# aw and the bias rows spread by products of high and low parts, x loaded from two queues, in the head of a graph layer's kernel

## The chip, the cores and the metric

The kernel runs on one core of a Trainium2 chip. The metric is the device time of one execution in microseconds (us), as the median of several runs. TensorE is called PE in the profile (PEld is its weight load), VectorE DVE, ScalarE ACT, GpSimd POOL and SyncE SP.

## The reference

A graph layer with two hops, a residual and a layer norm, over 16 batches of 512 nodes with 256 features, in float32:

```python
Xw = X @ Wv + bv
sj = Xw @ aw[:d, 0]
si = Xw @ aw[d:, 0]
e = leaky_relu(sj[:, None, :] + si[:, :, None] + ab[0], negative_slope=0.2)
alpha_matrix = A * exp(e)
transition = alpha_matrix / (sum(alpha_matrix, axis=-1, keepdims=True) + 1e-12)
for k in range(3):
    H = H + Xk @ Wk[k] + bk[k]
    Xk = einsum('bij,bjd->bid', transition, Xk)
out = layernorm(X + relu(H))
```

Wv is 256x256, bv 256, aw 512x1, ab one number, Wk 3x256x256 and bk 3x256.

## The kernel before, in words

The scores need only X times two columns, Wv aw[:d] and Wv aw[d:]. The kernel folds these columns out of Wv and aw once, in its head, and puts them beside Wk[0]: one weight tile `w_raw` holds Wk[2], Wk[1] (columns 0 to WA = 512), Wk[0] (256 columns) and the two folded columns. Full precision is made of two float32r parts, a rounded high part and the rest as the low part, and three products (high high, high low, low high; `split_product`, L380 to L382).

Per batch, with 128 nodes in a tile and four tiles:
- `features_b` (258 columns) gives X Wk[0] and the two score columns; VectorE adds `bias_row` and keeps it as `xw0` (`keep_xw0`, L706). `bias_row` holds the sum of the three bk rows and, in the column of sj, the scalar bv.(aw[:d] + aw[d:]) + ab.
- `features_a` (512 columns) gives X Wk[2] and X Wk[1].
- adj is transposed by VectorE in blocks of 32 (`turn_adj`, L695), multiplied with the exponential of the scores (`make_alpha`, L728) and split (ACT, VectorE and POOL, L575, L733, L931).
- `hop1` and `hop2` multiply with the transposed matrix; then come the residual and the norm.

Each engine has one queue, written out by hand. The head, which the change touches, stands ahead of the loop over the batches:
- SP issues the loads: four quarters of x of batch 0 in its natural layout (`x_res`), Wv, Wk[0], Wk[2], Wk[1], adj of batch 0, x of batch 1, and then the next ones. All DMAs of ACT (aw, bv, ab) come ahead of its table load; POOL issues bk behind its first memset.
- TensorE runs warm-ups (512 columns of zeros, `WARM_UPS` = 6, 4 and 3 in three groups) around `spread_aw` (aw on all partitions, one float32 product against ones, L461), `turn_natural` (eight transposes of x of batch 0, L409) and `sum_bias` (bk rows summed, L466, and bv spread, L468). It then waits for the split folded columns, and runs `features_b`, `spread_si` (L419) and `features_a` of batch 0, with the turn of x of batch 1 behind the second tile. `begin_hop1` follows: `features_b` of batch 1 and the first hop of batch 0, interleaved.
- ACT copies `aw_row` (L640), makes the high parts of x (L545), of Wk[0] (L645), of the folded columns (L647), copies `bv_row` and the bias sum (L649, L650) and makes the high part of Wk[2] and Wk[1] in one piece (L652).
- VectorE forms the four dots of Wv and `aw_row` (L858), the low parts of x (L701) and of the folded columns (L865), then two dots of bv and `aw_row` (L870) and two adds for the scalar, then keeps `xw0` and turns adj.
- POOL makes the identity and, once their high parts are there, the low parts of Wk[0] (L1005) and of Wk[2] and Wk[1] (L1008).

## Time and profile before

| | us |
|---|---|
| median of 3 runs | 342.45 |
| lowest and highest | 341.86, 346.32 |
| the profiled execution, its own time | 345.22 |
| the profiled execution, its span | 343.4 |

The profile holds one execution. The chain of waits follows the work that ended last back from the end, by the engine or instruction that released each step. A timeline lists an engine's instructions by time; a time to landing runs from a DMA's issue to the arrival of its last byte. Matmuls are pipelined, so that a row's duration is longer than the step from one to the next; a merged row (x6) gives the time of the group. The loop over the batches begins at about 33 us, with `begin_hop1` from 25 us on.

### The profile page before, as it was taken

What the parts mean: (1) busy time and instruction counts of PE and PEld (TensorE: products, weight loads), DVE (VectorE), ACT (ScalarE), POOL (GpSimd) and SP (SyncE); (2) the same over time, 40 slices, a digit from 0 to 9 for tenths busy, and PEclk for the clock granted to TensorE, in tenths of its full rate; (3) what the DMA queues carried; (4) which work ended last, traced back from release to release, by engine and by line L of the source; (5) the groups of instructions that cost most, each with busy time, mean ns of one, the idle gap of its engine ahead of it and who ended that gap; (6) DMA issues with size and microseconds to landing.
All of it is one profiled execution on the core that took longest, in us unless ns stands there. A gap on an engine that the chain in (4) does not pass through costs nothing.

```text
span 343.4 us, 6868 instructions
## 1 busy us (share of the span) xinstructions
PE 334.5 (97%) x2351; PEld 311.2 (91%) x2351; DVE 273.7 (80%) x689; ACT 256.7 (75%) x603; POOL 246.4 (72%) x280
## 2 busy tenths in 40 slices
PE   8999999999999999999999999999999999999992
PEld 4879898998989999898999989899998989999992
DVE  1588899697987979798797979889797967777675
ACT  2485948779696896969789696969869695979741
POOL 2436795978779596877959697786959774686822
PEclk9999999999999999999999999999999999999997
DMA  6999946887768487776848678784737563322204
GB/s 185 188 185 181 175 105 122 127 178 124 169 136 145 132 144 168 122 183 131 156 125 144 158 122 193 132 156 125 141 87 124 148 122 99 90 61 67 60 4 122
DMA packets 85162, 45.83 MB, mean 133 GB/s; under 512 B 33411, under 2 KB 83335, under 8 KB 85128
## 3 DMA queue, kind: packets, MB, share of 16 engines
q1 hardware_dynamic: 84628, 45.13, 64.9%
q8 instruction: 18, 0.29, 0.4%
q10 hardware_dynamic: 468, 0.27, 0.3%
q14 instruction: 16, 0.13, 0.2%
q0 software_dynamic: 32, 0.00, 0.0%
HBM read 36.97 MB, written 8.42 MB: 132 GB/s over the span
## 4 chain that ended last, share of the span: by engine, by line
PE 95%; DVE 3%; issue 0%; POOLq 0%; POOL 0%; DVEq 0%
PE feat_ps L380 13%; PE feat_ps L382 13%; PE feat_ps L381 13%; PE hop_ps L434 9%; PE hop_ps L436 9%; PE hop_ps L435 9%; PE hop_ps L451 8%; PE hop_ps L454 8%; PE hop_ps L450 8%; PE feat_ps L476 2%; PE hop_ps L409 1%; PE si_ps L461 1%; DVE h L758 1%; DVE y L768 0%; PE si_ps L419 0%; DVE stats L775 0%
## 5 line engine op out<-in xcount | busy, mean ns | idle before, releaser
L931 POOL TENSOR_TENSOR alpha_low<-expo,alpha_high 128x512 fp32r<-128x512 f32 x64 | 85.6, 1361 | 8.5 <-DVE alpha_high L733 8.5
L380 PE MATMUL feat_ps<-w_high,xt_high 128*128 128x512 f32 (+1 forms) x256 | 87.5, 342 | 0.5 <-DVE xw L706 0.4
L382 PE MATMUL feat_ps<-w_high,xt_low 128*128 128x512 f32 (+1 forms) x256 | 87.2, 341 | 0.0
L381 PE MATMUL feat_ps<-w_low,xt_high 128*128 128x512 f32 (+1 forms) x256 | 87.2, 341 | 0.0
L434 PE MATMUL hop_ps<-g_high,alpha_high 128*128 128x258 f32 x256 | 72.7, 284 | 0.0
L918 POOL TENSOR_TENSOR g_low<-g,g_high 128x256 fp32r<-128x256 f32 x60 | 51.9, 866 | 28.8 <-ACT g_high L581 28.6
L436 PE MATMUL hop_ps<-g_high,alpha_low 128*128 128x258 f32 x256 | 72.4, 283 | 0.0
L435 PE MATMUL hop_ps<-g_low,alpha_high 128*128 128x256 f32 x256 | 72.0, 281 | 0.0
L451 PE MATMUL hop_ps<-g_high,alpha_low 128*128 128x256 f32 x240 | 67.1, 279 | 0.0
L454 PE MATMUL hop_ps<-g_low,alpha_high 128*128 128x256 f32 x240 | 67.1, 279 | 0.0
L450 PE MATMUL hop_ps<-g_high,alpha_high 128*128 128x256 f32 x240 | 66.9, 279 | 0.0
L768 DVE SCALAR_TENSOR_TENSOR y<-h,x_res 128x256 f32<-128x256 f32 x64 | 57.8, 903 | 3.8
L586 ACT ACTIVATE squares<-y,total 128x256 f32<-128x256 f32 x60 | 30.6, 509 | 38.6 <-DVE y L768 37.6
L380 PEld LDWEIGHTS feat_ps<-w_high,xt_high 128*128 128x128 f32 x256 | 48.7, 190 | 6.3 <-DVE xw L706 0.6
L382 PEld LDWEIGHTS feat_ps<-w_high,xt_low 128*128 128x128 f32 x256 | 48.8, 191 | 5.8
L381 PEld LDWEIGHTS feat_ps<-w_low,xt_high 128*128 128x128 f32 x256 | 48.8, 191 | 5.3
L720 DVE TENSOR_TENSOR g_low<-feat_ps,g_high 128x256 fp32r<-128x256 f32 x64 | 26.5, 417 | 30.8 <-ACT xw L551 29.0
L435 PEld LDWEIGHTS hop_ps<-g_low,alpha_high 128*128 128x128 f32 x256 | 48.6, 190 | 0.0
L434 PEld LDWEIGHTS hop_ps<-g_high,alpha_high 128*128 128x128 f32 x256 | 48.4, 189 | 0.1
L436 PEld LDWEIGHTS hop_ps<-g_high,alpha_low 128*128 128x128 f32 x256 | 48.4, 189 | 0.0
L451 PEld LDWEIGHTS hop_ps<-g_high,alpha_low 128*128 128x128 f32 x240 | 45.1, 188 | 0.8
L450 PEld LDWEIGHTS hop_ps<-g_high,alpha_high 128*128 128x128 f32 x240 | 45.0, 188 | 0.7
(88 smaller groups left out, 684.7 us busy)
## 6 DMA issues: line engine op xcount, KB each, us to landing
a_blk<-in_adj_dram SPq DMA_DIRECT2D x64, 256.0 KB, 5.3
x_res<-in_x_dram SPq DMA_DIRECT2D x64, 128.0 KB, 2.7
out_dram<-y SPq DMA_DIRECT2D x60, 128.0 KB, 3.0
x_blk<-in_x_dram SPq DMA_DIRECT2D x56, 128.0 KB, 4.3
si_row<-si_nodes SPq DMA_DIRECT2D x13, 256.0 KB, 3.6
w_raw<-in_L_gnn_Wk_dram SPq DMA_DIRECT2D x3, 256.0 KB, 4.2
wv_sb<-in_L_gnn_Wv_dram SPq DMA_DIRECT2D x1, 256.0 KB, 3.5
out_dram<-y SPq DMA_DIRECT2D x4, 64.0 KB, 1.8
```

The lines of the kernel that those rows point to most:

```text
L380: pe.matmul(ps, xh, w_high[:, dt, c0:c1], start=(dt == 0), stop=False)
L381: pe.matmul(ps, xh, w_low[:, dt, c0:c1], start=False, stop=False)
L382: mm = pe.matmul(ps, xl, w_high[:, dt, c0:c1], start=False, stop=(dt == DT - 1))
L434: pe.matmul(ps[:, 0:D + 2], ah, g2_high[:, j, :], start=(j == 0), stop=False)
L435: pe.matmul(ps[:, 0:D], ah, g2_low[:, j, :], start=False, stop=False)
L436: mm = pe.matmul(ps[:, 0:D + 2], al, g2_high[:, j, :], start=False, stop=(j == NT - 1))
L450: pe.matmul(ps, ah, g1_high[:, j, :], start=(j == 0), stop=False)
L451: pe.matmul(ps, al, g1_high[:, j, :], start=False, stop=False)
L454: mm = pe.matmul(ps, ah, g1_low[:, j, :], start=False, stop=(j == NT - 1))
L768: dve.scalar_tensor_tensor(out=y[:, b.slot, t, :], in0=h[:, t % 2, :], scalar=0.0, in1=x_res[:, b.slot, t, :], op0=ALU.max, op1=ALU.add, a ...
L918: pool.tensor_tensor(g1_low[:, t, :], g1[:, t, :], g1_high[:, t, :].bitcast(F32), ALU.subtract).then_inc(g1_split, 1)
L931: pool.tensor_tensor(alpha_low[:, n.slot, j, :], expo[:, j, :], alpha_high[:, n.slot, j, :].bitcast(F32), ALU.subtract).then_inc(alpha_spl ...
```

## The change

- aw is loaded as two halves on one partition and split there by VectorE; two float32r products spread the high and the low part and add up in PSUM, in place of one float32 product.
- The three bk rows get two more columns, zeroed first. The scalar bv.(aw[:d] + aw[d:]) is one dot on one partition, written to row 0 of the sj column, and ab is loaded by POOL's queue into row 1 of it. ACT makes the high part of these rows, POOL the low part, and two float32r products sum all 258 columns over all partitions. bv is no longer spread, and the two dots and two adds on VectorE are gone.
- The first two quarters of x of batch 0 are issued by SP, the other two by ACT in place of ab.
- The warm-ups are 5 ahead of `spread_aw` and 5 behind `sum_bias`; none stands between `spread_aw` and the turn.
- ACT alternates the high parts of x and of Wk[0]; the split of Wk[2] and Wk[1] is done in two halves, the low part of the first by VectorE ahead of `keep_xw0`, of the second by POOL.

In the diff the list of semaphores is left out.

```diff
--- before.py
+++ after.py
@@ -12,7 +12,7 @@
 SLOPE = 0.2
 SUM_EPS = 1e-12
 VAR_EPS = 1e-5
-WARM_UPS = (6, 4, 3)
+WARM_UPS = (5, 5)
 
 
 Batch = namedtuple("Batch", "at pair slot")
@@ -101,15 +101,17 @@
         w_high = sb("w_high", [P, DT, WA + WB], F32R)
         w_low = sb("w_low", [P, DT, WA + WB], F32R)
         wv_sb = sb("wv_sb", [P, DT, D])
-        aw_sb = sb("aw_sb", [1, 2 * D])
+        aw_sb = sb("aw_sb", [1, 2, D])
+        aw_high = sb("aw_high", [1, 2, D], F32R)
+        aw_low = sb("aw_low", [1, 2, D], F32R)
         aw_row = sb("aw_row", [P, 2, D])
-        bv_sb = sb("bv_sb", [1, D])
-        bv_row = sb("bv_row", [P, D])
-        bk_rows = sb("bk_rows", [HOPS, D])
-        ones = sb("ones", [HOPS, P])
-        ab_col = sb("ab_col", [P, 1])
+        bv_sb = sb("bv_sb", [1, 1, D])
+        bias_rows = sb("bias_rows", [HOPS, WB])
+        bias_high = sb("bias_high", [HOPS, WB], F32R)
+        bias_low = sb("bias_low", [HOPS, WB], F32R)
+        ones = sb("ones", [HOPS, P], F32R)
+        bv_scratch = sb("bv_scratch", [1, 2, D])
         scratch = sb("scratch", [P, D])
-        dots = sb("dots", [P, 4])
         bias_row = sb("bias_row", [P, WB])
 
 
...
@@ -229,8 +234,7 @@
         wk_d = Wk.rearrange("k (p t) e -> k p t e", t=DT)
         wv_d = Wv.rearrange("(p t) e -> p t e", t=DT)
 
-        bias_ps = hop_ps[:, 2, 0:D]
-        bv_ps = hop_ps[:, 2, D:2 * D]
+        bias_ps = hop_ps[:, 2, 0:WB]
         aw_ps = si_ps[:, :]
         warm_ps = feat_ps[:, NT - 1, :]
 
@@ -292,8 +296,8 @@
                 for q in range(NQ):
                     sp.dma_start(a_blk[q * Q:(q + 1) * Q, n.slot], a_d[n.at, q]).then_inc(a_loaded[n.slot], 16)
 
-            def load_res(n):
-                for q in range(NQ):
+            def load_res(n, quarters=range(NQ)):
+                for q in quarters:
                     sp.dma_start(x_res[q * Q:(q + 1) * Q, n.slot], res_d[n.at, q]).then_inc(res_loaded[n.slot], 16)
 
             def next_x(m):
@@ -330,7 +334,7 @@
                     sp.dma_start(out_d[b.at, q], y[q * Q:(q + 1) * Q, b.slot]).then_inc(stored[b.slot], 16)
 
 
-            load_res(FIRST)
+            load_res(FIRST, range(NQ // 2))
             sp.dma_start(wv_sb[:, :, :], wv_d).then_inc(wv_loaded, 16)
             sp.dma_start(w_raw[:, :, WA:WA + D], wk_d[0]).then_inc(w0_loaded, 16)
             for c, k in enumerate((2, 1)):
@@ -375,6 +379,8 @@
                         pe.wait_ge(xt_split, DT * n.at + dt + 1)
                         if n == FIRST and c0 == WA:
                             pe.wait_ge(w0_split, dt + 1)
+                        if n == FIRST and c0 == 0:
+                            pe.wait_ge(wa_split[dt], 1)
                     xh = xt_high[:, slot3(n), dt, t * P:(t + 1) * P]
                     xl = xt_low[:, slot3(n), dt, t * P:(t + 1) * P]
                     pe.matmul(ps, xh, w_high[:, dt, c0:c1], start=(dt == 0), stop=False)
@@ -456,16 +462,20 @@
                     mm.then_inc(hop2_done, 1)
 
             def spread_aw():
-                pe.wait_ge(bias_ones_made, 1)
-                pe.wait_ge(aw_loaded, 16)
-                pe.matmul(aw_ps, ones[0:1, :], aw_sb[:, :], start=True, stop=True).then_inc(aw_spread, 1)
+
+                pe.wait_ge(ones_set, 1)
+                pe.wait_ge(aw_high_made, 1)
+                pe.matmul(aw_ps, ones[0:1, :], aw_high[:, :, :].rearrange("o h e -> o (h e)"), start=True, stop=False)
+                pe.wait_ge(aw_split, 1)
+                pe.matmul(aw_ps, ones[0:1, :], aw_low[:, :, :].rearrange("o h e -> o (h e)"),
+                          start=False, stop=True).then_inc(aw_spread, 1)
 
             def sum_bias():
 
-                pe.wait_ge(bk_loaded, 16)
-                pe.matmul(bias_ps, ones[:, :], bk_rows[:, :], start=True, stop=True)
-                pe.wait_ge(bv_loaded, 16)
-                pe.matmul(bv_ps, ones[0:1, :], bv_sb[:, :], start=True, stop=True).then_inc(bias_summed, 1)
+                pe.wait_ge(bias_high_made, 1)
+                pe.matmul(bias_ps, ones[:, :], bias_high[:, :], start=True, stop=False)
+                pe.wait_ge(bias_split, 1)
+                pe.matmul(bias_ps, ones[:, :], bias_low[:, :], start=False, stop=True).then_inc(bias_summed, 1)
 
             def warm_up(products):
 
@@ -510,16 +520,14 @@
 
             warm_up(WARM_UPS[0])
             spread_aw()
-            warm_up(WARM_UPS[1])
             pe.wait_ge(ident_made, 1)
             turn_natural(FIRST)
             sum_bias()
-            warm_up(WARM_UPS[2])
+            warm_up(WARM_UPS[1])
             pe.wait_ge(folded_split, 1)
             for t in range(NT):
                 features_b(FIRST, t)
             spread_si(FIRST)
-            pe.wait_ge(wa_split, 1)
             for t in range(NT):
                 features_a(FIRST, t)
                 if t == 1:
@@ -632,24 +640,28 @@
                         deviate(b, t)
 
 
-            act.dma_start(aw_sb[:, :], aw.rearrange("e o -> o e")).then_inc(aw_loaded, 16)
-            act.dma_start(bv_sb[:, :], bv.rearrange("(o e) -> o e", o=1)).then_inc(bv_loaded, 16)
-            act.dma_start(ab_col[:, :], ab.partition_broadcast(P)).then_inc(ab_loaded, 16)
+            act.dma_start(aw_sb[:, :, :], aw.rearrange("(h e) o -> o h e", h=2)).then_inc(aw_loaded, 16)
+            act.dma_start(bv_sb[:, :, :], bv.rearrange("(o h e) -> o h e", o=1, h=1)).then_inc(bv_loaded, 16)
+            for q in range(NQ // 2, NQ):
+                act.dma_start(x_res[q * Q:(q + 1) * Q, FIRST.slot], res_d[FIRST.at, q]).then_inc(res_loaded[FIRST.slot], 16)
             act.preload_act_table(ACT.Exp)
             act.wait_ge(aw_spread, 1)
             act.copy(aw_row[:, :, :].rearrange("p m e -> p (m e)"), aw_ps).then_inc(aw_kept, 1)
-            high_x(FIRST, 0)
-            high_x(FIRST, 1)
-            act.wait_ge(w0_loaded, 16)
+            act.wait_ge(bk_loaded, 16)
+            act.wait_ge(ab_loaded, 16)
+            act.wait_ge(bias_dot_made, 1)
+            act.copy(bias_high[:, :], bias_rows[:, :]).then_inc(bias_high_made, 1)
             for dt in range(DT):
+                high_x(FIRST, dt)
+                act.wait_ge(w0_loaded, 16)
                 act.copy(w_high[:, dt, WA:WA + D], w_raw[:, dt, WA:WA + D]).then_inc(w0_high_made, 1)
             act.wait_ge(dots_made, 2 * DT)
             act.copy(w_high[:, :, WA + D:], w_raw[:, :, WA + D:]).then_inc(folded_high_made, 1)
             act.wait_ge(bias_summed, 1)
-            act.copy(bv_row[:, :], bv_ps).then_inc(bv_kept, 1)
-            act.copy(bias_row[:, 0:D], bias_ps).then_inc(bias_sum_kept, 1)
+            act.copy(bias_row[:, :], bias_ps).then_inc(bias_sum_kept, 1)
             act.wait_ge(wa_loaded, 2 * 16)
-            act.copy(w_high[:, :, 0:WA], w_raw[:, :, 0:WA]).then_inc(wa_high_made, 1)
+            for dt in range(DT):
+                act.copy(w_high[:, dt, 0:WA], w_raw[:, dt, 0:WA]).then_inc(wa_high_made, 1)
             leaky(FIRST, 0)
             exponential(FIRST, 0)
             leaky(FIRST, 1)
@@ -848,8 +860,18 @@
                                       moments[:, LAST.slot, t, 0:1], inv_std[:, LAST.slot, t:t + 1],
                                       ALU.subtract, ALU.mult).then_inc(last_normalised, 1)
 
-            dve.memset(ones[:, :], 1.0).then_inc(bias_ones_made, 1)
-            dve.memset(bias_row[:, SI:WB], 0.0)
+            dve.memset(bias_rows[:, D:WB], 0.0).then_inc(bias_zeroed, 1)
+            dve.memset(ones[:, :].bitcast(F32), 1.0).then_inc(ones_set, 1)
+            dve.wait_ge(aw_loaded, 16)
+            dve.tensor_copy(aw_high[:, :, :], aw_sb[:, :, :]).then_inc(aw_high_made, 1)
+            dve.wait_ge(aw_high_made, 1)
+            dve.tensor_tensor(aw_low[:, :, :], aw_sb[:, :, :], aw_high[:, :, :].bitcast(F32),
+                              ALU.subtract).then_inc(aw_split, 1)
+            dve.wait_ge(bias_zeroed, 1)
+            dve.wait_ge(bv_loaded, 16)
+            dve.tensor_tensor_reduce(bv_scratch[:, :, :], bv_sb[:, :, :].to_broadcast([1, 2, D]), aw_sb[:, :, :],
+                                     1.0, 0.0, ALU.mult, ALU.add,
+                                     bias_rows[0:1, SJ:SJ + 1]).then_inc(bias_dot_made, 1)
 
             dve.wait_ge(wv_loaded, 16)
             dve.wait_ge(aw_kept, 1)
@@ -860,22 +882,13 @@
                                              w_raw[:, dt, column:column + 1]).then_inc(dots_made, 1)
                     dve.wait_ge(dots_made, half * DT + dt + 1)
             low_x(FIRST, 0)
-            low_x(FIRST, 1)
             dve.wait_ge(folded_high_made, 1)
             dve.tensor_tensor(w_low[:, :, WA + D:], w_raw[:, :, WA + D:], w_high[:, :, WA + D:].bitcast(F32),
                               ALU.subtract).then_inc(folded_split, 1)
-
-            dve.wait_ge(bv_kept, 1)
-            for half in range(2):
-                dve.tensor_tensor_reduce(scratch[:, :], bv_row[:, :], aw_row[:, half, :],
-                                         1.0, 0.0, ALU.mult, ALU.add,
-                                         dots[:, half:half + 1]).then_inc(bias_dots_made, 1)
-                dve.wait_ge(bias_dots_made, half + 1)
-            dve.tensor_tensor(dots[:, 2:3], dots[:, 0:1], dots[:, 1:2], ALU.add).then_inc(bias_dots_made, 1)
-            dve.wait_ge(bias_dots_made, 3)
-            dve.wait_ge(ab_loaded, 16)
-            dve.tensor_tensor(bias_row[:, SJ:SJ + 1], dots[:, 2:3], ab_col[:, :], ALU.add).then_inc(bias_made, 1)
-            dve.wait_ge(bias_made, 1)
+            low_x(FIRST, 1)
+            dve.wait_ge(wa_high_made, 1)
+            dve.tensor_tensor(w_low[:, 0, 0:WA], w_raw[:, 0, 0:WA], w_high[:, 0, 0:WA].bitcast(F32),
+                              ALU.subtract).then_inc(wa_split[0], 1)
             dve.wait_ge(bias_sum_kept, 1)
             for t in range(NT):
                 keep_xw0(FIRST, t)
@@ -988,7 +1001,9 @@
                     inverse_std(b, 1, slice(EARLY, NT))
 
             pool.memset(warm[:, :].bitcast(F32), 0.0).then_inc(warm_made, 1)
-            pool.dma_start(bk_rows[:, :], bk).then_inc(bk_loaded, 16)
+            pool.dma_start(bias_rows[:, 0:D], bk).then_inc(bk_loaded, 16)
+            pool.wait_ge(bias_zeroed, 1)
+            pool.dma_start(bias_rows[1:2, SJ:SJ + 1], ab.rearrange("(o e) -> o e", o=1)).then_inc(ab_loaded, 16)
             pool.memset(ident[:, :], 0.0).then_inc(ident_zeroed, 1)
             pool.wait_ge(ident_zeroed, 1)
             pool.affine_select(out=ident[:, :], in_=ident[:, :], compare_op=ALU.not_equal, fill=1.0,
@@ -1000,13 +1015,16 @@
             pool.memset(mean_square[:, :], 1.0 / D ** 3)
             pool.memset(var_eps[:, :], VAR_EPS)
 
+            pool.wait_ge(bias_high_made, 1)
+            pool.tensor_tensor(bias_low[:, :], bias_rows[:, :], bias_high[:, :].bitcast(F32),
+                               ALU.subtract).then_inc(bias_split, 1)
             for dt in range(DT):
                 pool.wait_ge(w0_high_made, dt + 1)
                 pool.tensor_tensor(w_low[:, dt, WA:WA + D], w_raw[:, dt, WA:WA + D],
                                    w_high[:, dt, WA:WA + D].bitcast(F32), ALU.subtract).then_inc(w0_split, 1)
-            pool.wait_ge(wa_high_made, 1)
-            pool.tensor_tensor(w_low[:, :, 0:WA], w_raw[:, :, 0:WA], w_high[:, :, 0:WA].bitcast(F32),
-                               ALU.subtract).then_inc(wa_split, 1)
+            pool.wait_ge(wa_high_made, DT)
+            pool.tensor_tensor(w_low[:, 1, 0:WA], w_raw[:, 1, 0:WA], w_high[:, 1, 0:WA].bitcast(F32),
+                               ALU.subtract).then_inc(wa_split[1], 1)
             for j in range(NT):
                 low_alpha(FIRST, j)
             low_x(THIRD, 0)
```

## Rows read from the trace of the kernel before

**Rows 1.** The page, part 4: shares of the chain that ended last, by engine.
```profile
PE 95%; DVE 3%; issue 0%; POOLq 0%; POOL 0%; DVEq 0%
```

**Rows 2.** Stretches: busy of PE, PEld, DVE, ACT, POOL; granted clock, DMA share, GB/s.
```profile
2.50:5.00 2.50, 2.50 (x6) 1.33 (x5) 0.00 (x0) 0.81 (x1) 0.51 (x7) 1.00 0.79 211
...
10.00:15.00 5.00, 5.00 (x15) 3.87 (x16) 2.83 (x10) 2.88 (x7) 2.74 (x3) 1.00 1.21 181
```

**Rows 3.** Timeline of PE in the head: start, duration, instructions.
```profile
1.32 2.93 PE L476 MATMUL feat_ps<-warm 128*128 128x512 f32 x6 [1.32 <-POOL warm L990]
4.18 2.07 PE L461 MATMUL si_ps<-aw_sb,ones 1*128 1x512 f32 x2
6.18 2.08 PE L476 MATMUL feat_ps<-warm 128*128 128x512 f32 x4
8.05 1.91 PE L409 MATMUL hop_ps<-ident,x_res 128*128 128x128 f32 x8
...
10.91 1.05 PE L468 MATMUL hop_ps<-bv_sb,ones 1*128 1x256 f32 x2
11.89 1.65 PE L476 MATMUL feat_ps<-warm 128*128 128x512 f32 x3
```

**Rows 4.** Chain of waits from 13.5 to 25.5: start, duration, piece.
```profile
13.54 0.21 PE feat_ps L380
...
15.66 0.12 PE feat_ps L381
...
17.36 0.44 DVE xw L706
...
18.49 0.24 PE feat_ps L380
...
24.80 0.24 PE feat_ps L382
25.14 0.36 PE feat_ps L380
```

**Rows 5.** Timelines of DVE, ACT and POOL, columns as in rows 3.
```profile
7.03 0.43 DVE L858 CUSTOM_DVE_ANT_0 scratch<-wv_sb,aw_row 128x256 f32<-128x256 f32 x1 [6.03 <-ACT aw_row L640]
...
9.83 1.47 DVE L701 TENSOR_TENSOR xt_low<-hop_ps,xt_high 128x512 fp32r<-128x512 f32 x2 [0.97 <-ACT xt_high L545]
...
17.70 1.29 DVE L695 STREAM_TRANSPOSE at<-a_blk 128x512 f32<-128x512 f32 x2
19.98 0.69 DVE L728 TENSOR_TENSOR expo<-at,expo 128x512 f32<-128x512 f32 x1 [0.99 <-ACT expo L571]
20.71 0.43 DVE L733 CAST alpha_high<-expo 128x512 fp32r<-128x512 f32 x1
...
6.29 0.59 ACT L640 COPY aw_row<-si_ps 128x512 f32<-128x512 f32 x1 [2.98 <-PE si_ps L461]
...
12.53 1.06 ACT L652 CAST w_high<-w_raw 128x1024 fp32r<-128x1024 f32 x1
...
10.97 1.41 POOL L1005 TENSOR_TENSOR w_low<-w_raw,w_high 128x256 fp32r<-128x256 f32 x2 [7.96 <-ACT w_high L645]
```

**Rows 6.** DMAs: SP's issues by time; issues from narrow windows, median us to landing last.
```profile
2.17 0.43 SPq L297 DMA_DIRECT2D x_res<-in_x_dram  x1
...
6.95 1.87 SPq L293 DMA_DIRECT2D a_blk<-in_adj_dram  x1
...
12.32 0.43 SPq L297 DMA_DIRECT2D x_res<-in_x_dram  x1
...
x_res<-in_x_dram SPq DMA_DIRECT2D x1, 128.0 KB, 2.6
...
x_res<-in_x_dram SPq DMA_DIRECT2D x1, 128.0 KB, 3.3
...
x_res<-in_x_dram SPq DMA_DIRECT2D x1, 128.0 KB, 6.6
...
a_blk<-in_adj_dram SPq DMA_DIRECT2D x1, 256.0 KB, 9.9
...
bk_rows<-in_L_gnn_bk_dram POOLq DMA_DIRECT2D x1, 3.0 KB, 3.1
```

More of the change, by code:

```diff
@@ L161, in gnn_resnorm @@
         dots_made = sem("dots_made")
-        bias_ones_made = sem("bias_ones_made")
+        ones_set = sem("ones_set")
+        aw_high_made = sem("aw_high_made")
+        aw_split = sem("aw_split")
         aw_spread = sem("aw_spread")
@@ L166, in gnn_resnorm @@
         bias_sum_kept = sem("bias_sum_kept")
-        bv_kept = sem("bv_kept")
-        bias_dots_made = sem("bias_dots_made")
-        bias_made = sem("bias_made")
+        bias_zeroed = sem("bias_zeroed")
+        bias_dot_made = sem("bias_dot_made")
+        bias_high_made = sem("bias_high_made")
+        bias_split = sem("bias_split")
         w0_high_made = sem("w0_high_made")
@@ L174, in gnn_resnorm @@
         wa_high_made = sem("wa_high_made")
-        wa_split = sem("wa_split")
+        wa_split = [sem(f"wa_split{dt}") for dt in range(DT)]
         natural_turned = sem("natural_turned")
```

## The prediction

> **What bounds the kernel now.** I read the page's chain of waits first: TensorE holds 95% of it [rows 1], so a change is worth only what it takes out of TensorE's own order of work, or out of the few waits in it. The edits touch nothing after the head, so I went to TensorE's timeline there. It runs six warm-ups, the product that spreads aw (two passes, 2.07 us), four warm-ups, eight transposes (1.91), the bias products (from the turn's end at 9.96 to 11.9, so 2.0), three warm-ups, and then `features_b` of batch 0 at 13.54. No other engine has a piece in the chain before 17.36 [rows 3, 4]: the inputs of `features_b` were ready and the three warm-ups, not a wait, hold its start. What the reader is to see: the head is bounded by TensorE's queue, at a low clock. The granted clock stands as 1.00 in these stretches [rows 2], but the warm-ups of 512 columns take 0.43 us apiece and a product of 258 columns 0.21, which is 1.2 GHz. At 15.66 the step of 258 columns falls to 0.12 (2.4 GHz), behind three warm-ups and nine products of features [rows 3, 4].
>
> Then I looked for what comes next if the head gets shorter. VectorE starts to turn adj of batch 0 at 17.70. From there to 25.14, where `features_b` of batch 1 starts and needs what VectorE made last, it stands idle only 0.99, for ACT's exponential [rows 5]. TensorE gets there at 25.04 [rows 4]: the two queues meet within 0.1 us. And the last quarter of that adj was issued at 6.95 and took 9.9, so it landed at 16.85, only 0.85 before its use. The last quarter of x of batch 1 landed at 12.32 + 6.6 = 18.9 and is turned behind the twelfth product of `features_a`, near 21.2 [rows 6]. The DMA engines are full there, share 1.21 [rows 2]. So three things stand close together: TensorE's queue, VectorE's queue behind adj, and the loads.
>
> **The change part by part.** I lay out the new head from these rows.
>
> *aw.* Before, it was used at 4.18 without a wait. It is issued at 0.75; the first x quarter lands 2.6 after issue and bk 3.1 [rows 6]. So it lands between 3.35 and 4.1; I take 3.6. New on VectorE are the high copy and the low part of 512 elements on one partition, of which there is no row. On 128 partitions the same lengths take 0.43 and 0.69 [rows 5]; I take these as the upper bound and the value, since the rows' times go with the elements of a row, and 0.1 each as the lower bound. aw_low stands at 4.8. TensorE's two new products are 0.43 each where the old passes took 2.07; with five warm-ups in front instead of six they wait for aw, and the second ends near 5.4 (before 6.25). ACT's copy (0.59) gives `aw_row` at 6.05 instead of 6.88 [rows 5].
>
> *The scalar.* One dot of 512 elements (0.5 to 0.85, from 0.43 for 256; I take 0.75) runs on VectorE from 4.8 to 5.55, while it would wait for ACT anyway. Without that cover it costs its 0.75. The two dots and two adds that it replaces ran under the three warm-ups and were hidden too. ab's DMA is now issued by POOL behind bk's, between 2.0 and 2.8, and lands by 5.1 to 5.9 at bk's 3.1. Behind it on POOL waits `ident`, made near 3.6 and needed at 5.4: hidden. ACT now waits for bk, ab and the dot in front of `high_x`; when its copy ends at 6.05 all three are there. `bias_high` takes it to 6.45 (0.37 for such a length), POOL's low part 0.7 more [rows 5], to 7.2.
>
> *x from two queues, the turn moved.* SP issues two x quarters less, so all behind them on SP's queue (wv, the weights, adj, x of batch 1) is issued 0.9 earlier, two issues of 0.43 to 0.47. The last x quarter was issued at 2.17 and landed 3.3 later, at 5.5 [rows 6]; ACT issues its last near 2.05, so 5.4. ACT's table load comes 0.5 later, where ACT stood idle 2.98 [rows 5]. The turn starts at 5.4 instead of 8.05 and ends at 7.3; the bias products take 2 x 0.22, to 7.75; five warm-ups of 0.43 end at 9.9.
>
> *What must be ready then.* ACT: `high_x` 0 to 7.05, w0 to 7.4, `high_x` 1 to 7.95, w0 to 8.3, folded to 8.5. VectorE: four dots at 0.47 from 6.1 to 8.0 (wv, issued 0.9 earlier, is there), `low_x` 0 (half of 1.47) to 8.75, folded to 9.15, `low_x` 1 to 9.9, needed only by the fourth product. So `features_b` starts at 9.95, 3.6 earlier: 1.2 for aw's products, 1.55 for the bias, 1.3 for three warm-ups, less 0.45 of waiting for aw. All three queues arrive within 0.8 of each other; any one may slip by 0.5 and cost no more than that.
>
> *The clock.* Nine of the 24 products ran at the low clock; with five warm-ups in front instead of three I take nine again (bounds: none and all 24, 0.1 each). Then everything up to `features_a` moves with it: 18.49 - 3.6 = 14.9. In front of it VectorE's new subtraction for WA's weights (0.69) sits before four `keep_xw0` at 0.36. ACT found those weights at 12.53 without waiting [rows 5], so they land by then, or by 11.6 with the issues earlier: 11.6 + 0.6 + 0.7 + 1.45 = 14.35, hidden; at the bound of 12.5 `features_a` starts at 16.0.
>
> *What is late next.* TensorE alone would reach batch 1's `features_b` at 14.9 + (25.04 - 18.49) = 21.45, plus 0.3 because x of batch 1 lands at 18.0 and is wanted at 17.7: 21.75. But VectorE can't turn adj before it lands, 16.85 - 0.9 = 15.95, though it is free at 14.4. From there its work is 25.14 - 17.70 - 0.99 = 6.45, so 22.4. Adj now ends last, and the gain at that point is 25.14 - 22.4 = 2.75 of the 3.6 made in the head. Behind it the same queues run in the same order and nothing in the chain is a load, so I move the rest as a block.
>
> Against the one profiled execution: span 343.4, own time 345.22, so 340.65 and 342.45 after. The median shown is 342.45, 2.8 under its profiled execution; taking 2.75 from it gives 339.7.
>
> No row of before has two large queues at once, so what they do to each other is bounded by nothing and by x's own 128 KB issues, 0.43 to 0.47 for each quarter: x at 5.4 to 6.4, and with the later turn 22.4 to 22.75. A rule of the Trainium skill speaks against the two queues: DMA: Bandwidth & Descriptors, "Queues, rings and completion order", says that an engine serves the queue rows that hold work in turn, a packet at a time, so ACT's x would share with SP's wv; no run shown has such a pair.
>
> **Rivals.**
> 1. *The whole head gain comes through*: adj lands by 15.2. For: TensorE is 0.65 ahead of VectorE in the sum above, so it needs no more. Against: the full DMA engines. Gain 3.4: 339.05.
> 2. *The loads don't move.* Adj still lands at 16.85, because the engines are full and the issues don't decide. Then 16.85 + 6.45 = 23.3, gain 1.85: 340.6. Against: before 5 us the engines were busy 0.79 [rows 2], so earlier issues find room. The late weights above (16.0 + 6.55 = 22.55) and a shared queue (22.75) lie between this and the forecast.
> 3. *The clock rises later.* All of `features_b` runs slowly: 9.95 + 5.2, `features_a` at 16.45, batch 1 at 23.1: gain 2.0. Each us of `features_a` at 1.2 GHz costs 0.5 more; a rise at 18.7 leaves 0.9: 341.55.
> 4. *Slower, at the same place.* TensorE's warm-ups are three fewer and it now waits for aw before 5.4; if the rise comes after 20.5 the whole gain is gone, and at 23 the time is 343.7. For: before, 14 us of busy TensorE passed at the low clock. Against: behind the last warm-ups stand the same products as before, and sooner.
> That the change does nothing because warm-ups bind again is no rival of its own: they do bind at 9.9, but earlier by 3.6.
>
> **How the numbers follow.** Forecast 0.45, its own range 338.9 to 340.3; rival 1 0.17; rival 2 0.15; rival 3 0.15; rival 4 0.08. The range of 338.4 to 342.0 takes in rivals 1 and 2 and most of 3; outside it lie rival 4, the late end of rival 3, and the scatter of the runs (the lowest of three was 0.6 under the median) on the low side. A difference of 2% is 6.8 us, about what a measurement of this kernel can tell from no change. The largest gain that the rows allow is about 4, the largest loss of rival 4 a few us: faster by over 2% gets 0.01, slower 0.01, within 0.98.
>
> **What would show it.** Two aw products of 0.43 ending near 5.4; the turn at 5.4; `features_b` at 9.9; the 258-column step falling to 0.12 between 11 and 13.5; VectorE idle 1 to 1.5 before its first adj turn near 15.9; TensorE idle 0.3 to 0.7 before batch 1's `features_b` at 22.4; from 25 on every row 2.75 earlier. If x lands after 6.4, if ACT sits on ab, or if the rest doesn't move as a block, the sum is wrong.

## The result and the profile after

| | kernel before | changed kernel |
|---|---|---|
| median of 15 runs, us | 344.38 | 342.19 |
| lowest and highest | 341.86, 346.35 | 341.5, 343.47 |
| profiled execution, own time and span | 345.22, 343.4 | 342.19, 340.4 |

The ratio is 0.9936, 95% interval 0.9912 to 0.9961: the kernel is faster by 2.2 us (1.3 to 3.0). The forecast was 339.7 with a range of 338.4 to 342.0, so the median lies 0.2 above the range. The forecast gain was 2.75. With twelve more runs the kernel before has a median of 344.38, not the 342.45 of its first three.

TensorE's timeline of the head of the changed kernel answers to [rows 3]:

```profile
1.32 2.50 PE L486 MATMUL feat_ps<-warm 128*128 128x512 f32 x5 [1.32 <-POOL warm L1003]
3.75 0.79 PE L468 MATMUL si_ps<-aw_high,ones 1*128 1x512 f32 x1
4.35 0.62 PE L470 MATMUL si_ps<-aw_low,ones 1*128 1x512 f32 x1
6.52 1.95 PE L415 MATMUL hop_ps<-ident,x_res 128*128 128x128 f32 x8 [1.55 <-DMA x_res<-in_x_dram]
8.40 0.58 PE L476 MATMUL hop_ps<-bias_high,ones 3*128 3x258 f32 x1
8.78 0.41 PE L478 MATMUL hop_ps<-bias_low,ones 3*128 3x258 f32 x1
9.12 2.50 PE L486 MATMUL feat_ps<-warm 128*128 128x512 f32 x5
11.43 0.42 PE L386 MATMUL feat_ps<-w_high,xt_high 128*128 128x258 f32 x1
...
12.50 0.32 PE L388 MATMUL feat_ps<-w_high,xt_low 128*128 128x258 f32 x1
12.66 0.28 PE L386 MATMUL feat_ps<-w_high,xt_high 128*128 128x258 f32 x1
```

The split products are shorter than the old ones, but not as short as I meant them to be. The two of aw take 1.22 from 3.75 to 4.97, against 0.86 in the forecast and 2.07 before, and aw is spread by 4.97 instead of 6.25. The two of the bias rows take 0.72 from 8.40 to 9.12, against 0.45 and 2.0. But then TensorE stands still 1.55 for x, which no row of before has. The chain of waits names the load (start, duration, piece), and further down it has the start of batch 1's `features_b`, as in [rows 4]:

```profile
2.01 4.37 DMA x_res<-in_x_dram
6.38 0.14 issue
6.52 0.46 PE hop_ps L415
...
22.44 0.23 PE feat_ps L388
22.67 0.12 issue
22.79 0.36 PE feat_ps L386
```

The last quarter of x, issued by ACT at 2.01, took 4.37 to land, where SP's at 2.17 took 3.3 [rows 6]. `features_b` of batch 0 starts at 11.43 instead of 13.34, that of batch 1 at 22.79 instead of 25.14: 2.35 at the point where the forecast said 2.75. VectorE's and ACT's timelines, as in [rows 5]:

```profile
2.41 0.41 DVE L866 CAST aw_high<-aw_sb 1x512 fp32r<-1x512 f32 x1 [1.38 <-DMA aw_sb<-in_L_gnn_aw_dram]
2.86 0.68 DVE L868 TENSOR_TENSOR aw_low<-aw_sb,aw_high 1x512 fp32r<-1x512 f32 x1
3.47 0.76 DVE L872 CUSTOM_DVE_ANT_0 bv_scratch<-bv_sb,aw_sb 1x512 f32<-1x512 f32 x1
...
15.01 0.43 DVE L718 TENSOR_TENSOR xw<-feat_ps,bias_row 128x258 f32<-128x258 f32 x1 [0.29 <-PE feat_ps L388]
15.36 1.29 DVE L707 STREAM_TRANSPOSE at<-a_blk 128x512 f32<-128x512 f32 x2
...
5.01 0.58 ACT L649 COPY aw_row<-si_ps 128x512 f32<-128x512 f32 x1 [1.23 <-PE si_ps L470]
5.80 0.41 ACT L653 CAST bias_high<-bias_rows 3x258 fp32r<-3x258 f32 x1 [0.21 <-DMA bias_rows<-in_L_gnn_ab_dram]
```

aw is there at 2.41, 1.2 sooner than I took. On one partition the copy and the subtraction take 0.41 and 0.68, where the same lengths take 0.43 and 0.69 on 128 partitions [rows 5]; the dot of 512 takes 0.76, where I took 0.75. VectorE turns adj at 15.36 right behind its last `keep_xw0`: it does not wait for adj. The loads, last quarter of adj (timeline of SP, then issue to landing):

```profile
5.90 1.38 SPq L297 DMA_DIRECT2D a_blk<-in_adj_dram  x1
...
a_blk<-in_adj_dram SPq DMA_DIRECT2D x1, 256.0 KB, 8.0
```

It landed at 13.9, not at 15.95. And there is a second surprise: behind batch 1's `features_b` the span has 340.4 - 22.79 = 317.6 us, where the kernel before has 343.4 - 25.14 = 318.3. The rest did not move as a block.

### The profile page after: what moved, and what is told of

Same layout as the page of the kernel before. It is cut to its first block, busy times and chain, and to the rows that moved or that the text cites. A ratio compares the mean times of both kernels' runs of the same rounds, so it can differ in the third digit from the quotient of the medians.

```text
span 340.4 us, 6861 instructions
## 1 busy us (share of the span) xinstructions
PE 329.9 (97%) x2346; PEld 309.1 (91%) x2346; DVE 270.1 (79%) x688; ACT 256.5 (75%) x604; POOL 248.2 (73%) x282
## 4 chain that ended last, share of the span: by engine, by line
PE 94%; DVE 3%; DMA 1%; issue 0%; ACTq 0%; POOLq 0%; DVEq 0%; POOL 0%
PE feat_ps L386 13%; PE feat_ps L388 13%; PE feat_ps L387 13%; PE hop_ps L440 9%; PE hop_ps L442 9%; PE hop_ps L441 9%; PE hop_ps L460 8%; PE hop_ps L457 8%; PE hop_ps L456 8%; DMA x_res<-in_x_dram 1%; PE hop_ps L415 1%; PE feat_ps L486 1%; DVE h L770 1%; DVE y L780 0%; PE si_ps L425 0%; DVE stats L787 0%
## 5 line engine op out<-in xcount | busy, mean ns | idle before, releaser
L931 POOL TENSOR_TENSOR g_low<-g,g_high 128x256 fp32r<-128x256 f32 x60 | 51.1, 852 | 30.1 <-ACT g_high L589 29.8
L780 DVE SCALAR_TENSOR_TENSOR y<-h,x_res 128x256 f32<-128x256 f32 x64 | 50.8, 794 | 3.8
```

The costliest lines, as they stand in the source:

```text
L780: dve.scalar_tensor_tensor(out=y[:, b.slot, t, :], in0=h[:, t % 2, :], scalar=0.0, in1=x_res[:, b.slot, t, :], op0=ALU.max, op1=ALU.add, a ...
L931: pool.tensor_tensor(g1_low[:, t, :], g1[:, t, :], g1_high[:, t, :].bitcast(F32), ALU.subtract).then_inc(g1_split, 1)
```

## The experiments

All have the same milestones, read from their timelines in us. "Turn" is the start of the eight transposes of x of batch 0, "falls" is where the step of the 258-column products goes from 0.21 to 0.12 (the clock rises), and "behind" is the span minus the start of batch 1's `features_b`. One row is one profiled execution; the medians are of other executions too.

| kernel | turn | features_b, batch 0 | falls | features_b, batch 1 | behind | span |
|---|---|---|---|---|---|---|
| before | 8.05 | 13.34 | 15.5 | 25.14 | 318.3 | 343.4 |
| before_again | 6.61 | 10.24 | before it | 23.29 | 318.3 | 341.6 |
| before_third | 6.65 | 10.29 | before it | 22.10 | 318.4 | 340.5 |
| x_two_queues_alone | 6.80 | 9.89 | before it | 22.36 | 318.2 | 340.6 |
| before_moved_tiles | 8.05 | 13.34 | 15.5 | 25.19 | 317.6 | 342.8 |
| before_no_warm_ups | 5.76 | 9.64 | 14.4 | 22.70 | 318.3 | 341.0 |
| changed kernel | 6.52 | 11.43 | 12.5 | 22.79 | 317.6 | 340.4 |
| after_again | 5.86 | 10.76 | 11.5 | 21.96 | 317.6 | 339.6 |
| x_one_queue | 5.10 | 10.01 | 13.6 | 22.49 | 317.6 | 340.1 |
| x_one_queue_again | 5.42 | 10.33 | 12.1 | 21.96 | 317.6 | 339.6 |
| wv_by_act | 6.45 | 11.35 | 14.8 | 23.78 | 317.6 | 341.4 |
| warm_5_2 | 6.48 | 10.25 | 13.1 | 22.47 | 317.5 | 340.0 |
| products_only | 7.20 | 11.21 | 13.6 | 23.10 | 317.6 | 340.7 |
| no_warm_ups | 5.11 | 9.66 | 13.0 | 22.06 | 317.6 | 339.7 |

**x from one queue.** The changed kernel, with

```diff
-            load_res(FIRST, range(NQ // 2))
+            load_res(FIRST)
...
-            for q in range(NQ // 2, NQ):
-                act.dma_start(x_res[...], res_d[FIRST.at, q]).then_inc(res_loaded[FIRST.slot], 16)
```

> The changed kernel with all four quarters of x of batch 0 issued by SP again; the rest stays, so that ACT issues only aw and bv. In the changed kernel the last quarter landed at 6.38, 4.4 us after ACT issued it at 2.01; the quarter that SP issued at 2.17 before landed at 5.5. Theory A, ACT's x shares the DMA engines with wv and Wk[0], which SP issues beside it: x lands at 5.4 to 5.6, the turn starts 0.9 earlier (5.6 instead of 6.52), wv and all behind it on SP come 0.9 later (wv lands near 6.2), features_b of batch 0 starts at 10.6 instead of 11.43, and the span is 0.4 to 0.8 shorter than 340.4. Theory B, the loads of this execution were late for another reason, or the later wv (dots at 6.2 instead of 5.73) eats the gain: features_b stays at 11.2 to 11.6 and the time does not move by more than 0.2.

Measured: 341.62, ratio to before 0.9915 (0.9886 to 0.9944). The last quarter landed 2.8 after its issue and the turn started at 5.10 without a wait, 1.4 earlier than with two queues. VectorE now waited for wv, for 2.11, until 6.03. Theory A holds for the loads. For the time it gives little: `features_b` at 10.01, but 17 of its products ran at 1.2 GHz instead of five, and batch 1's came 0.3 earlier. A second profiled execution:

> The changed kernel with x from SP alone, profiled a second time. There the turn began at 5.10 and features_b of batch 0 at 10.01, but the 258-column step fell only at 13.5, so that 1.4 us of earlier start left 0.3 at batch 1's features_b (22.49 against 22.79). Theory A (the clock's moment is the execution's): the turn is at 5.1 again, the rise anywhere from 11 to 15, and batch 1's features_b at 22.5 plus half of the difference. Theory B (an earlier start is always paid back by the clock): the rise at 13.5 and 22.49 again.

The turn waited for x until 5.42 this time, the step fell at 12.1, and batch 1's `features_b` came at 21.96: the clock's moment is the execution's (theory A), not a fixed payback.

**wv by ACT in place of x.** In the changed kernel `load_res(FIRST)` is whole again and ACT issues

```diff
-            sp.dma_start(wv_sb[:, :, :], wv_d).then_inc(wv_loaded, 16)
...
+            act.dma_start(wv_sb[:, :, :], wv_d).then_inc(wv_loaded, 16)
```

> The changed kernel with all four quarters of x issued by SP and wv by ACT in their place, behind aw and bv. Theory A (sharing between the two queues costs whatever is second in one of them): x again lands late, about 6, since wv is issued at 1.6 on the other queue; wv lands near 5.2; gain half of that of x from one queue, features_b at 11.0. Theory B (what counts is how many bytes are issued ahead on the same queue): x at 5.5, wv at 5.2, features_b at 10.5 and the time 0.7 to 1.0 under the changed kernel's.

Measured: 342.65, ratio 0.9951 (0.9928 to 0.9974). x was late again, as theory A says (turn at 6.45 behind a wait of 1.48), though SP now issued all of it. Theory B is wrong: x is late when a second queue loads something large beside it, and it does not matter which of the two engines issues x. The last quarter took 4.1 to land here and 3.7 to 4.6 in the four executions with x from two queues, against 2.8 to 3.6 in the nine with SP alone. This kernel is slower than x from one queue by 1.0, part of it by the late rise at 14.8.

**Two trailing warm-ups instead of five.**

```diff
-WARM_UPS = (5, 5)
+WARM_UPS = (5, 2)
```

> The changed kernel with two warm-ups behind the bias products instead of five. In the changed kernel the last input of features_b, VectorE's part of the folded columns, stood at 10.2, and the warm-ups held the start to 11.43; the 258-column step fell from 0.21 to 0.12 at 12.7. Theory A (the clock rises at the same moment as long as TensorE is busy): features_b starts at 10.35, 11 or 12 of its products run slowly instead of five, and 1.1 us of start turns into 0.4 to 0.5 of gain. Theory B (the clock rises by what went before, and fewer warm-ups put it off): it rises 1 to 3 us later, features_b ends at the same time or up to 1 us later, and the time is the same or 0.5 to 1 longer.

Measured: 341.96, ratio 0.9933 (0.9907 to 0.9958). `features_b` at 10.25, at least twelve slow products instead of five, 0.3 earlier at batch 1: nearly theory A's numbers, though the step fell 0.6 later, not at the same moment, and the times can't be told from no difference.

**The products alone**, with x from SP and the warm-ups of before:

```diff
-WARM_UPS = (5, 5)
+WARM_UPS = (6, 4, 3)
...
             spread_aw()
+            warm_up(WARM_UPS[1])
...
             sum_bias()
-            warm_up(WARM_UPS[1])
+            warm_up(WARM_UPS[2])
```

> Of the change only the split products of aw and of the bias rows, the scalar as one dot, ab by POOL and ACT's and POOL's new order; x comes from SP alone and the warm-ups are 6, 4 and 3 as before, four of them between aw and the turn. Theory A (TensorE's queue is the bound and each part of the change counts by its length): the old 2.07 and 2.0 us of products become 0.86 and 0.45, so the turn starts at 6.9 instead of 8.05 and features_b at 10.7 instead of 13.34, as the warm-ups there are only three; that is earlier than in the changed kernel (11.43), and the gain over before is 2.4 to 2.8 us. Theory B (ACT's and VectorE's parts bind once the turn is at 6.9): features_b at 11.0 to 11.4, gain 2.0 to 2.3.

Measured: 341.57, ratio 0.9917 (0.9894 to 0.994), turn at 7.20, `features_b` at 11.21. The start lies in theory B's range, but no wait stands in front of it: the three warm-ups end last, as in theory A, and the pairs of products are longer than its 0.86 and 0.45, as above. By medians the gain is 2.9. The kernel is as fast as the whole change: the two queues and the other count of warm-ups add nothing that shows.

**x from two queues alone**, in the kernel before, with ab's spread load moved behind bk on POOL:

```diff
...
-            act.dma_start(ab_col[:, :], ab.partition_broadcast(P)).then_inc(ab_loaded, 16)
+            for q in range(NQ // 2, NQ):
+                act.dma_start(x_res[...], res_d[FIRST.at, q]).then_inc(res_loaded[FIRST.slot], 16)
...
```

> The kernel before with x from two queues and nothing else of the change: SP issues two quarters, ACT the other two in place of ab, and POOL issues ab (spread over the partitions as before) behind bk. Theory A (TensorE's queue holds the turn at 8.05 and x, now landing near 6.4 instead of 5.5, stays hidden; loads behind it 0.9 earlier are hidden too): nothing moves, features_b at 13.34 to 13.54, ratio 0.998 to 1.002. Theory B (the earlier loads count by themselves, adj or the later ones): 0.3 to 0.9 us faster.

Measured: 344.38 beside 344.48, ratio 1.0001 (0.9965 to 1.0038). No difference shows, as theory A says, but the interval of some 1.3 us to either side does not exclude theory B's 0.3 to 0.9. The profiled execution had the early clock (next), so its milestones don't compare with the first profile's. In it VectorE's addition of ab to the sj column took 2.32, where it takes 0.16 in before_again, and ended with POOL's 2.40 for the weights' low part at 13.5; TensorE then waited 1.45 for `xw0`, 0.52 in the other executions. The changed kernel has this addition no more.

**The unchanged kernels again.**

> The kernel before, unchanged, profiled a second time. In its first profile the last quarter of adj of batch 0 landed at 16.85, the 258-column step fell at 15.5, batch 1's features_b began at 25.14, and 318.3 us of span followed, while the changed kernel and the four experiments so far have 317.6 behind that point each. Theory A (loads and the clock's rise belong to the execution): here adj lands by 15, the rise is elsewhere than 15.5, features_b of batch 0 is again at 13.54, and the span is 341.5 to 343, with 317.6 behind batch 1's features_b. Theory B (they belong to the kernel): adj at 16.8, rise at 15.5, 318.3 behind.

> The kernel before, unchanged, a third profile. In the first its clock rose at 15.5 and batch 1's features_b began at 25.14; in the second it rose near 5 us, inside aw's product, and that point came at 23.29, behind adj's landing at 16.95. Theory A (two kinds of head, by whether the clock rises near 5 or behind 12): one of the two again, with the span at 341.6 or at 342.9 to 343.5 to match. Theory B (the second was a rare one): a rise behind 12 and a span of 343.4.

Their own times were 343.4 and 342.25, where the first was 345.22. TensorE's timeline of before_again:

```profile
4.18 1.46 PE L461 MATMUL si_ps<-aw_sb,ones 1*128 1x512 f32 x2
5.57 1.20 PE L476 MATMUL feat_ps<-warm 128*128 128x512 f32 x4
6.61 1.11 PE L409 MATMUL hop_ps<-ident,x_res 128*128 128x128 f32 x8
```

Beside [rows 3] the same instructions take 1.46 instead of 2.07, 1.20 instead of 2.08 and 1.11 instead of 1.91: the clock rose to 2.4 GHz within aw's product, near 5, behind the six warm-ups, though the granted clock of the stretch reads 1.00 as it did at 1.2 GHz [rows 2]. So the kernel before has two heads, 3 us apart at batch 0's `features_b`. The clock's rise belongs to the execution, as before_again's theory A says, but the rest behind batch 1's `features_b` belongs to the kernel, 318.3 as in theory B, and adj did not come by 15 but about when it did at first. before_third shows the early head again, with a span of 340.5, 1.1 under the early case of its theory A. The runs without a profile reach 346.35, so there may be more kinds than these two.

The early head is also where adj is late (before_again: VectorE's timeline, the last `keep_xw0`, the turn of adj and the low part of x of batch 1; SP's issue of the last quarter; TensorE's turn of x of batch 1):

```profile
13.45 0.43 DVE L706 TENSOR_TENSOR xw<-feat_ps,bias_row 128x258 f32<-128x258 f32 x1 [0.31 <-PE feat_ps L382]
16.95 1.31 DVE L695 STREAM_TRANSPOSE at<-a_blk 128x512 f32<-128x512 f32 x2 [3.07 <-DMA a_blk<-in_adj_dram]
...
21.58 1.28 DVE L701 TENSOR_TENSOR xt_low<-hop_ps,xt_high 128x512 fp32r<-128x512 f32 x2
...
6.86 1.54 SPq L293 DMA_DIRECT2D a_blk<-in_adj_dram  x1
...
19.14 1.22 PE L409 MATMUL hop_ps<-ident,x_res 128*128 128x128 f32 x8 [0.96 <-DMA x_res<-in_x_dram]
```

VectorE waits 3.07 for adj. From there to batch 1's `features_b` it is 23.29 - 16.95 = 6.34, close to the forecast's 6.45, but this agreement is no proof that adj binds. VectorE's last piece for `features_b`, `xt_low`, ended at 22.86, while TensorE went through the other half of `features_a` without a wait and came at 23.29. What held TensorE was x of batch 1, the load behind adj on SP's queue: the turn of it waited 0.96 for the DMA, and the chain of waits goes back to that load (issued at 12.02, 7.08 to landing) and not to adj. In before_third adj was turned from 15.75 behind a wait of 1.84, and TensorE's turn of x of batch 1 waited 0.56. Of the changed kernel:

> The changed kernel, unchanged, profiled a second time. In its first profile the 258-column step fell at 12.65, 3.5 us behind the start of the bias products; in three experiments with the same or nearly the same products ahead it fell at 13.1, 13.5 and 14.85. Theory A (the moment differs from execution to execution, whatever the kernel): it falls somewhere else between 12 and 16 here, with features_b again at 11.4, and the span follows it by 0.5 us for each us. Theory B (the products ahead set it): 12.65 again within 0.2 and the span 340.4.

The step fell at 11.5, `features_b` of batch 0 came at 10.76 because x came sooner (the wait is 0.88, not 1.55), span 339.6. Theory A in the main: the moment differs, though it fell a little ahead of theory A's 12 to 16 and the start moved too. In none of the nine profiled executions with the new products or without warm-ups did the clock rise before 11.

**The tiles moved.** In the kernel before, unused tiles and wider small ones, so that x_blk and all behind it stand where the changed kernel has them:

```diff
         aw_sb = sb("aw_sb", [1, 2 * D])
+        pad_a = sb("pad_a", [1, 2, D])
+        pad_b = sb("pad_b", [1, 2, D])
...
-        bv_row = sb("bv_row", [P, D])
-        bk_rows = sb("bk_rows", [HOPS, D])
+        bk_rows = sb("bk_rows", [HOPS, WB])[:, 0:D]
+        bv_row = sb("bv_row", [P, WB])[:, 0:D]
+        small = sb("small", [P, WB])
...
+        pad_c = sb("pad_c", [1, 2, D])
```

> The kernel before with only the placement of its tiles in SBUF changed: unused tiles and the widths of the small ones are those of the changed kernel, so that x_blk, x_res and all tiles behind them stand where they stand there. Three looks at kernels with the old placement have 318.2 to 318.3 us behind batch 1's features_b, six with the new one 317.5 to 317.6, and the 0.65 comes in small steps along all batches. Theory A (the placement of the tiles makes TensorE's operands 0.2% quicker to fetch): 317.6 behind batch 1's features_b, the head as before, median 0.65 us under before. Theory B (it comes from the head: what state it leaves, the phase of the loads, or the place of the instructions): 318.25 again and a ratio of 1.000.

Measured: 343.48, ratio 0.9961 (0.9929 to 0.9993). Its head is the late one, the same as in the first profile to 0.05 (25.19), and 317.6 stand behind: theory A for the pace. In the steady part of the loop one batch follows the last after 19.88 to 19.89 in each of the five executions with the old placement and after 19.83 to 19.85 here, 19.84 in the changed kernel. Theory A's cause, operands that are quicker to fetch, is not shown. The groups of TensorE's instructions show next to nothing: the low part of g as moving operand gives 0.2, and the high part goes 0.1 the other way. A larger change is VectorE's, in the residual with `x_res`. Both groups in before_third and then in this kernel (busy us, mean ns of one):

```profile
L435 PE MATMUL hop_ps<-g_low,alpha_high 128*128 128x256 f32 x256 | 72.0, 281 | 0.0
...
L768 DVE SCALAR_TENSOR_TENSOR y<-h,x_res 128x256 f32<-128x256 f32 x64 | 58.7, 916 | 3.8
```

```profile
L439 PE MATMUL hop_ps<-g_low,alpha_high 128*128 128x256 f32 x256 | 71.8, 280 | 0.0
...
L772 DVE SCALAR_TENSOR_TENSOR y<-h,x_res 128x256 f32<-128x256 f32 x64 | 49.5, 773 | 3.8
```

This group has a mean of 903 to 920 ns in the five executions with the old placement and of 705 to 805 in the nine with the new one. Whether it has to do with TensorE's 0.65 stays open. The median is no evidence for the size of 0.65 either: the interval of the ratio runs from 0.2 to 2.4 us, and the two lowest runs, 340.37 and 340.5, are 1.5 and 1.4 under the lowest of the kernel before (341.86), which no profile here accounts for.

**No warm-ups.** The changed kernel with x from SP and `WARM_UPS = (0, 0)`:

> The changed kernel with x from SP alone and no warm-ups at all (0 and 0). The turn waits for x (4.9 to 5.4), features_b for VectorE's folded columns and low parts, near 9.7. Theory A (warm-ups pay by raising the clock early): without them TensorE runs the turn, features_b and part of features_a at 1.2 GHz, the 258-column step falls only after 13.5 (or the 512-column step after features_b), batch 1's features_b begins at 22.7 to 24 and the time is 0.5 to 1.5 us over x from one queue (341.6). Theory B (with the turn near 5 the clock rises where it rises anyway): 22.0 to 22.5, the same time within 0.3.

```profile
2.65 0.76 PE L468 MATMUL si_ps<-aw_high,ones 1*128 1x512 f32 x1 [2.65 <-DVE aw_high L864]
3.27 0.79 PE L470 MATMUL si_ps<-aw_low,ones 1*128 1x512 f32 x1
5.11 1.96 PE L415 MATMUL hop_ps<-ident,x_res 128*128 128x128 f32 x8 [1.05 <-DMA x_res<-in_x_dram]
6.99 0.58 PE L476 MATMUL hop_ps<-bias_high,ones 3*128 3x258 f32 x1
7.37 0.41 PE L478 MATMUL hop_ps<-bias_low,ones 3*128 3x258 f32 x1
9.66 0.55 PE L386 MATMUL feat_ps<-w_high,xt_high 128*128 128x258 f32 x1 [1.87 <-DVE w_low L884]
...
13.00 0.29 PE L386 MATMUL feat_ps<-w_high,xt_high 128*128 128x258 f32 x1
```

Measured: 341.29, ratio 0.9916 (0.9888 to 0.9944), all eight runs within 340.98 and 342.05. TensorE idles 5.6 in three waits and the step still falls at 13.0. Theory B: 0.33 under x from one queue. It has the lowest median of all, 0.9 under the changed kernel's, though the two intervals overlap. The same in the kernel before, with `WARM_UPS = (0, 0, 0)` and nothing else:

> The kernel before with its warm-ups set to 0, 0 and 0 and nothing else: the old float32 products, x from SP alone, the old placement of tiles. aw is there at about 2.1, its product takes 2.0 at 1.2 GHz, the turn waits for x (5.5), the bias products end at 9.4, and VectorE's folded columns are there at about 9.6 to 10.2. Theory A (what the change gains in the head is the length of TensorE's queue before features_b, and most of that length is warm-ups): features_b begins at 9.7 to 10.3, the clock rises between 12 and 15, batch 1's features_b at 22.0 to 23.2, and 318.3 behind it: 1.3 to 2.5 us under before. Theory B (the split products are needed for the gain, or TensorE's idle time puts the rise off beyond 15): batch 1's features_b at 24 or later and a ratio above 0.997.

Measured: 342.93, ratio 0.9958 (0.9935 to 0.9981). Theory A: one edited line gives about two thirds of the change's gain, 0.42% against 0.64%, with intervals that overlap.

## Why the prediction was wrong

- *The base.* The failing step is "taking 2.75 from it gives 339.7". The sum was worked out inside one execution with a late clock and an own time of 345.22; taken from that it gives the 342.45 that the text also has, and the changed kernel's profiled execution took 342.19. Fifteen runs have a median of 344.38; 2.75 from that is 341.6, and the measured 342.19 lies 0.6 above it. The median shown was of three runs, 341.86, 342.45 and 346.32, from a kernel with two heads, and I carried the gain of the late head over to a value that by its size stands for the early one (the early executions profiled took 342.25, 342.4 and 343.4; the run of 342.45 itself was not profiled). The spread of 4.5 us in three runs was there to be read; "the scatter of the runs (the lowest of three was 0.6 under the median)" read only its lower side. That the profiled executions agree, 342.45 forecast and 342.19 measured, is partly luck: 0.4 less was gained in the head and 0.65 more behind it.
- *x from two queues*, "so 5.4", was mis-sized: 6.38. The upper bound of 6.4 held. It cost 1.1 at the turn. The rule of the Trainium skill that the prediction names (DMA: Bandwidth & Descriptors, "Queues, rings and completion order") fits the experiments: the turn began at 5.1 to 5.4 with x from one queue, and at 6.45 with wv on the other. That the engines take turns packet by packet, no run here shows.
- *aw, the scalar, the bias rows, ab*: right for VectorE's durations, to 0.1. TensorE's two pairs were mis-sized, 1.22 for 0.86 and 0.72 for 0.45; aw landed sooner, so that no 0.45 was waited for it and aw was spread at 4.97, ahead of the forecast's 5.4. bias_high waited 0.21 for ab, without effect, since x was later.
- *"All three queues arrive within 0.8"*: not tested by the changed kernel, whose warm-ups ended last; without warm-ups the folded columns bind, at 9.66.
- *`features_b` at 9.95*: 11.43. 1.1 of it is x, the rest the bias products, 0.7 instead of 0.45 from the turn's end to the warm-ups, and 0.15 in the warm-ups.
- *The clock, nine slow products*: five, worth 0.4 back. Rival 3, all 24 slow, was no execution's case; wv_by_act came nearest with sixteen.
- *"Adj now ends last"*: not here, where it landed at 13.9 and VectorE was free at 15.36, and not in the early heads of before either. There VectorE waited for adj until 16.95 and 15.75, but TensorE was held by x of batch 1, not by VectorE. The term of 6.45 was wrong in kind: it runs to TensorE's own start at 25.14, while VectorE's last piece for it, `xt_low` (23.43, 1.28 long), ended at 24.71. The load behind adj, to which the forecast gave 0.3, was the one to watch.
- *The gain at batch 1's `features_b`*: 2.35 for 2.75, near it by errors that cancel. TensorE's own queue was forecast to be there at 21.45; 1.5 of later start less 0.4 of clock make 22.55 of it, and it came at 22.79, without a wait for adj or for x of batch 1.
- *"I move the rest as a block"*: no. 0.65 more came behind that point, from the placement of the tiles, a part of the change that the diff shows (new names and widths in the list of tiles) and that I priced at nothing.
- *Rival 4*: with the changed products the clock never rose later than 14.8.

What the gain is made of, by the milestones: 0.65 is placement, shown by moving the tiles alone in one profiled execution. The rest is time of TensorE's queue before `features_b`, and by the executions profiled it exists only where the clock rises late. The early heads of before reach batch 1 at 22.10, 22.36 (x_two_queues_alone) and 23.29, the changed kernel at 21.96 and 22.79, so there is little or nothing to gain there. In late heads the new products with the old warm-ups bring 25.14 to 23.10, and taking the warm-ups away alone brings it to 22.70. The two gains don't add up: with both, it is 22.06, and batch 0's `features_b` starts at the same time without warm-ups whether the products are split or not (9.66 and 9.64), as VectorE's folded columns hold it in one case and the old products in the other. The 0.64 between 22.70 and 22.06 is the step that falls at 13.0 instead of 14.4, and so may be the execution's. What the split products are worth without warm-ups is not shown. Why the clock rose near 5 in three of five executions of heads with six warm-ups in front of the float32 product, and in none of the others, stays open.

## What to carry to other kernels

Warm-ups in front of a short head are work in TensorE's queue like any other: remove them all in one experiment before tuning their number. Here, with the changed products and x from one queue, ten, thirteen and none gave 341.62, 341.57 and 341.29, which the runs can't tell apart. Before a forecast in tenths of a per cent, read the spread of the runs and at which kind of execution the profile is; a sum belongs to its own profile, and only the ratio can be carried over. A new or resized tile moves all tiles behind it, so compare with the old code in the new placement. And a sum that comes out right can still have the wrong cause: ask which engine waited, and for what, before believing it.

## What the runs showed of the hardware that I had not expected

- TensorE's clock can rise near 5 us or between 11.5 and 15.5 in executions of similar heads; in the same kernel (before) near 5 twice and at 15.5 once, 3 us of `features_b` apart. The granted clock of the profile reads 1.00 in both.
- The placement of tiles in SBUF alone changes TensorE's steady pace by 0.65 in 318 us, in small steps of 0.04 to 0.05 in each batch of 19.9: 318.2 to 318.4 in five executions with one placement, 317.5 to 317.6 in nine with the other. VectorE's residual with `x_res` takes 903 to 920 ns with the first and 705 to 805 with the second.
- A load of 128 KB issued at about 2 us lands after 2.8 to 3.6 when the other large loads stand behind it on its own queue (nine executions), and after 3.7 to 4.6 when a second queue is loading (five).
- A DMA of 2 KB (aw) was in use 1.3 to 1.7 after its issue at 0.75, under the 2.1 to 2.6 that the first x quarter took to land.
- VectorE's addition of one column took 2.32 instead of 0.16 in x_two_queues_alone, while POOL's 2.40 for the weights' low part ran; both ended at 13.5. No experiment here separates the cause.
